# Expert layer of an audio tower: gate and up halves as one float32 product each, in place of three reduced products

## The chip, the cores and the metric

The kernel runs on one core of one Trainium2 chip. Times are device microseconds of one execution. Three runs of the kernel before took 439.95, 441.05 and 443.12 us; the median, 441.05 us, is what the changed kernel is compared with. The profile comes from one execution recorded by the hardware profiler.

## The reference, cut to what matters

The input is `x`, 8 sequences of 256 positions with 128 features. A gated recurrence gives `h` of 257 positions; attention over 8 heads is added; then the feed-forward layer is added, and this one holds the change:

```
gate_logits = xf @ gate_w + gate_b;  top-2 of 16 experts, weights cw
he = einsum('nd,edh->enh', xf, expert_w1) + expert_b1          # 16 experts and one shared, D=128, 2*I=192
g  = clip(he[..., ::2],  -gate_clamp, gate_clamp)              # the gate half
u  = clip(he[..., 1::2], -up_clamp,   up_clamp)                # the up half
te = g * sigmoid(g * alpha) * gate_scale * (u + up_shift)
y  = einsum('ne,end->nd', cw, einsum('enh,ehd->end', te, expert_w2) + expert_b2)
```

All experts are computed for all positions and weighted by `cw`. Inputs and results are float32.

## The kernel before, in words

**Tiling.** Features lie on the 128 partitions, positions along the free dimension. The 8 sequences are 4 units of two (`s` = 0, 1), each 258 columns wide (W; 257 positions and one of padding). The 17 layers of 96 inner features (16 experts and the shared one) are laid end to end and cut into 13 chunks (NF) of 128 features. A chunk `c` of a unit needs: a gate half and an up half (`half_`, L1091), a product that spreads the expert weights (`cw_`, L1111), clips (`clip_gate`, `clip_up`, L866 and L872), a tanh, `gated` (L878), two multiplications on VectorE or GpSimd, and a part of the down product (`down`, L1122), which is a float32 product of `w2` and `te`.

**The halves.** The weights of both halves were split once, in the setup, into a high part `w1h` (rounded to the reduced float32r kind by ScalarE, L548) and a low part `w1l` (VectorE, `low_weights`, L933 to L936), out of a staging area that lies in `pt` (L290). The normalised input `xn2` is split for each unit into `xh` (ScalarE, L618) and `xl` (VectorE, L864). Each half of a chunk is then three products for each of the two sequences, added up in one PSUM slot:

```
mm(o, w1h[:, k, c, :], xh[:, s, :], stop=False)
mm(o, w1h[:, k, c, :], xl[:, s, :], start=False, stop=False)
last = mm(o, w1l[:, k, c, :], xh[:, s, :], start=False)
```

A unit has 26 halves, the kernel 104, and so 624 such products.

**Order.** The units are software pipelined in five steps. In step -2 the recurrence (T) of unit 0 runs, in -1 the attention (A) of unit 0 beside the recurrence of unit 1, in two looped steps the feed-forward (F) of a unit beside A of the next and T of the one after, then F beside A, then F alone. In each step the pieces are sorted by hand-written times (`TIMES`, L73; `plan`, L126), and every engine issues its own pieces in that one order. No engine passes over a piece that waits. TensorE's results go through four PSUM slots (NSLOT) that are taken in the same order; `gbuf`, `ubuf` and `tbuf` have three places each (NB), `te` has eight.

**Around the change.** In its late part a step copies or splits `xn2` for the next F (`split`, L614 on ScalarE and L862 on VectorE); TensorE waits for `xl` before the first half of a unit (L1094) and, in the first looped step, for the whole setup of VectorE (L1096). ScalarE waits for that setup before it first writes `pt` in the attention of unit 0 (L607). SyncE loads `x`, constants, `w1`, `sel` and `w2` at the start (L379 to L384), and later writes queries and keys to memory and reads them back in another layout (`spill`, L396 to L410), which the attention of the next step needs.

Of the kernel before, what the change touches and what calls it, by code (L numbers as in the profile page):

```python
# [21 lines left out]
F32 = mybir.dt.float32  # L22
F32R = mybir.dt.float32r
# [4 lines left out]
P = 128  # L28
# [23 lines left out]
for _name, _n in (("wtok", 3 * P), ("btok", 3), ("cmat", P), ("omat", P), ("wq", P), ("wk", P), ("wv", P),  # L52
# [29 lines left out]
        "route": (12.16, 13.44, 13.84, 13.95, 14.05),  # L82
        "late": {"split": 14.98, "cwt": 15.0, "keep": 15.83},
        "token": (-0.27, 1.08, 1.46, 2.69, 3.78, 5.46, 6.46, 7.12, 7.66, 8.53),
# [10 lines left out]
        "route": (12.68, 13.66, 14.06, 14.17, 14.45),  # L95
        "late": {"split": 15.0, "cwt": 15.1, "keep": 16.01},
    },
# [10 lines left out]
        "route": (12.16, 13.23, 13.66, 14.06, 14.07),  # L108
        "late": {"split": 16.08, "cwt": 15.2, "keep": 15.29},
        "token": (-1.21, -1.19, -1.09, -1.0, -0.9, 0.41, 3.08, 4.57, 4.58, 8.65),  # L110
# [101 lines left out]
def build(nc, x_in, consts_in, sel_in, w1_in, w2_in, spill, out):  # L212
    ctx = ExitStack()
    with ctx:
# [9 lines left out]
        sel = sb("sel", [P, NF, P], F32R)  # L224
        w1h = sb("w1h", [P, 2, NF, P], F32R)
        w1l = sb("w1l", [P, 2, NF, P], F32R)
        w2 = sb("w2", [P, NF, P])
# [48 lines left out]

        xh = sb("xh", [P, 2, W], F32R)
        xl = sb("xl", [P, 2, W], F32R)
        cwt = sb("cwt", [P, 2, W], F32R)
# [9 lines left out]
        sel_stage = te[:, :, :, :].rearrange("p c s n -> p (c s n)")[:, 0:NF * P]  # L289
        w1_stage = pt[:, :, :, :].rearrange("p c h n -> p (c h n)")[:, 0:2 * NF * P]  # L290

        slot_mem = [ctx.enter_context(nc.psum_tensor(f"slot{i}", [P, 2, 512], F32)) for i in range(NSLOT)]

        def const(name):
# [15 lines left out]
        s_init, s_clear, s_hot = sem("constants_set"), sem("tiles_cleared"), sem("hot_rows_written")  # L310
        s_zero, s_high = sem("tiles_zeroed"), sem("high_weights")
        s_seta, s_setd = sem("act_setup"), sem("dve_setup")
        names = ("zmin zpos zabs ef ti tm ucw dlog wlog rmax half drel rfac gfac dec trm rar fin ed eq er "
                 "efin rg rr den term state rec es h1 rs1 rs2 qh kh vpad spill_q spill_k stack bq bk nm "
                 "nml rden h2n h2 xh xl cwl gtop gexp gclip uclip th gg te").split()
        S = {n: sem("r_" + n) for n in names}
# [54 lines left out]
        SMALL = 19  # L371
        SETUP = 10
        INIT = 4
# [3 lines left out]
        @block.sync  # L377
        def _(sp):
            sp.dma_start(xt[:, :, :], x_units[0]).then_inc(s_x, 16)  # L379
            sp.dma_start(cst[:, 0:NFIRST], consts_in[:, 0:NFIRST]).then_inc(s_first, 16)  # L380
            sp.dma_start(cst[:, NFIRST:], consts_in[:, NFIRST:]).then_inc(s_const, 16)
            sp.dma_start(w1_stage, w1_in).then_inc(s_w1, 16)
            sp.dma_start(sel_stage, sel_in).then_inc(s_sel, 16)
            sp.dma_start(w2[:, :, :], w2_in.rearrange("p (c n) -> p c n", n=P)).then_inc(s_w2, 16)  # L384

            def token(st, u, k):
                if k == 1 and u + 1 < UNITS:
                    released(sp, st, ("zh",))
                    sp.dma_start(xt[:, :, :], x_units[u + 1]).then_inc(s_x, 16)

            def project(st, u):

                for k, name in enumerate(("q", "k")):
                    ge(sp, name + "h", u + 1)
                    released(sp, st, (name,))
                    sp.dma_start(spill[u][2 * k:2 * k + 2].rearrange("k p s n -> p k s n"),  # L396
                                 (qhl, khl)[k][:, :, :, :].bitcast(F32)).then_inc(S["spill_" + name], 16)
                if st.kind == -2:
                    sp.wait_ge(s_zero, 1)
                ge(sp, "h2n", 2 * u)  # L400
                sp.wait_ge(S["spill_q"], 16 * (u + 1))
                for r, src in enumerate((0, 1, 0)):
                    sp.dma_start(qs[32 * r:32 * r + 32, :, :, :].bitcast(F32),  # L403
                                 spill[u][src].rearrange("(t p) s n -> p s t n", p=32)).then_inc(S["stack"], 16)
                sp.wait_ge(S["spill_k"], 16 * (u + 1))
                for r, src in enumerate((2, 2, 3)):
                    by_head = spill[u][src].rearrange("(t i p) s n -> i p s t n", i=2, p=16)
                    for i in range(2):
                        sp.dma_start(ks[32 * r + 16 * i:32 * r + 16 * i + 16, :, :, i, :].bitcast(F32), by_head[i])\  # L409
                          .then_inc(S["stack"], 16)  # L410

            def store(st, u):
# [93 lines left out]
        def _(act):  # L506
# [6 lines left out]
            def token(st, u, k):  # L513
# [22 lines left out]
                elif k == 5:  # L536
# [8 lines left out]
                    if st.kind == -2:  # L545
                        tables(SET_EXP_LN)
                        act.wait_ge(s_w1, 16)
                        a(w1h[:, :, :, :].rearrange("p k c n -> p (k c n)"), w1_stage, ACT.Copy).then_inc(s_high, 1)  # L548
                        act.wait_ge(s_sel, 16)
                        a(sel[:, :, :].rearrange("p c n -> p (c n)"), sel_stage, ACT.Copy).then_inc(s_high, 1)  # L550

# [49 lines left out]
            def st_(st, u, s, c, t):  # L601
                name = ("st", s, c, t)
                if (c, t) == (0, 0):
                    if s:
                        filled(act, st, ("pv", 0))
                    elif st.kind == -1:
                        act.wait_ge(s_setd, SETUP)  # L607
                    else:
                        ge(act, "h2n", 2 * u)
# [3 lines left out]

            def split(st, u):  # L614
                released(act, st, ("xc", 2))
                if st.kind != -1:
                    filled(act, st, ("u", NF - 1))
                a(xh[:, :, :], xn2[:, :, :], ACT.Copy).then_inc(S["xh"], 1)  # L618

# [59 lines left out]
            def clamps():  # L679
# [12 lines left out]
            run(act, {"token": token, "center": center, "variance": variance, "project": project, "mlast": mlast,  # L692
                      "plast": plast, "st": st_, "split": split, "route": route, "cwt": cwt_, "keep": keep,
                      "g": gate_half, "u": up_half, "cw": cw_, "out": out_})
# [3 lines left out]
        def _(dve):  # L698
# [36 lines left out]
            def token(st, u, k):  # L735
# [3 lines left out]
                if st.kind == -2 and k != 4:  # L739
                    mixer_products(v, dve, st, u, k)  # L740
                if st.kind == -2 and k == 9:
                    low_weights()

# [117 lines left out]

            def split(st, u):  # L862
                ge(dve, "xh", u + 1)
                v.tensor_tensor(xl[:, :, :], xn2[:, :, :], xh[:, :, :].bitcast(F32), ALU.subtract).then_inc(S["xl"], 1)  # L864

            def clip_gate(st, u, c):  # L866
# [65 lines left out]

            def low_weights():  # L933
                dve.wait_ge(s_high, 1)
                then(v.tensor_tensor(w1l[:, :, :, :].rearrange("p k c n -> p (k c n)"), w1_stage,
                                     w1h[:, :, :, :].rearrange("p k c n -> p (k c n)").bitcast(F32), ALU.subtract))  # L936

            for tile in (ks[0:KR, :, :, :, :], qs[KR:KR + H, :, :, N:W], bq[:, :, :], bk[:, :, :], cwt[:, :, N:W]):
# [9 lines left out]
            run(dve, {"token": token, "scale": scale, "project": project, "max": max_, "mtop": mtop, "norm": norm,  # L948
                      "gate": gate_, "route": route, "split": split, "clip_gate": clip_gate, "clip_up": clip_up,
                      "gated": gated, "cw": cw_, "add": add})  # L950
# [3 lines left out]
        def _(pe):  # L954
# [136 lines left out]
            def half_(st, u, c, k):  # L1091
                name = ("gu"[k], c)
                if (c, k) == (0, 0):
                    ge(pe, "xl", u + 1)  # L1094
                    if st.kind == 0:
                        pe.wait_ge(s_setd, SETUP)  # L1096
                take(pe, st, name)
                for s in range(2):
                    o = slot(st, name)[:, s, 0:W]
                    mm(o, w1h[:, k, c, :], xh[:, s, :], stop=False)  # L1100
                    mm(o, w1h[:, k, c, :], xl[:, s, :], start=False, stop=False)
                    last = mm(o, w1l[:, k, c, :], xh[:, s, :], start=False)
                fill(last, st, name)
# [7 lines left out]
            def cw_(st, u, c):  # L1111
# [3 lines left out]
                if c == 0:  # L1115
                    pe.wait_ge(s_high, 2)
                    ge(pe, "h2", u + 1)
# [108 lines left out]
```

## Time and profile before

| what | value |
|---|---|
| median of three runs | 441.05 us (439.95 to 443.12) |
| profiled execution | span 434.7 us from its first to its last instruction; its time beside that is not listed |
| mean granted TensorE clock | 0.870 of full speed |
| TensorE (PE) busy, matmuls | 334.7 us, 77% |
| TensorE weight loads (PEld) | 269.7 us, 62% |
| VectorE (DVE) busy | 322.2 us, 74% |
| ScalarE (ACT) busy | 243.9 us, 56% |
| GpSimd (POOL) busy | 157.3 us, 36% |

The median lies 6.4 us above the profiled span. Busy shares are averages over steps with different limits. A program's float32 product appears in the trace as two matmul records, each with a weight load of its own; a float32r product as one. Records overlap in time, so the duration of a record is not what it costs: the distance from one start to the next is. All matmuls but the transposes bear the line of a helper, L956, and are told apart by their tiles.

### The profile page before, as it was taken

The numbers are of one execution on the slowest core, as the hardware profiler recorded it, in microseconds if no ns is written. First come the engines' busy times: TensorE is split into PE (matmuls) and PEld (weight loads), VectorE is DVE, ScalarE is ACT, GpSimd is POOL, SyncE is SP. The second block draws the span as 40 slices with busy tenths as digits, with TensorE's granted clock in tenths as the row PEclk, the third lists the DMA queues.
The fourth block names the chain that finished last, engine by engine and source line by source line (L and its number), as shares of the span: only waits on it lengthen the run. The fifth ranks groups of instructions, "written<-read, shape, count | busy, mean of one in ns | idle before, by whom it ended". The sixth has DMA issues, their size and how long they took to land.

```text
span 434.7 us, 6229 instructions
## 1 busy us (share of the span) xinstructions
PE 334.7 (77%) x2160; PEld 269.7 (62%) x2160; DVE 322.2 (74%) x500; ACT 243.9 (56%) x412; POOL 157.3 (36%) x125
## 2 busy tenths in 40 slices
PE   4028089875787998997869998987799997778863
PEld 1015068554477685884658676967677786667752
DVE  7894577235488779696798599696884599697991
ACT  2647425543466755863666566834584685475541
POOL 1000751010054585341346466330242165163761
PEclk9658558987976999996987999998899999698995
DMA  7302900006600000029000000065000000000000
GB/s 283 155 0 99 169 1 2 2 0 171 98 0 2 0 2 2 0 99 147 24 0 0 0 0 0 0 178 90 2 0 2 2 0 2 19 8 0 1 2 24
DMA packets 12407, 17.21 MB, mean 40 GB/s; under 512 B 984, under 2 KB 9184, under 8 KB 12256
## 3 DMA queue, kind: packets, MB, share of 16 engines
q1 hardware_dynamic: 12384, 16.91, 15.9%
q8 instruction: 13, 0.21, 0.2%
q14 instruction: 10, 0.08, 0.1%
HBM read 11.63 MB, written 5.28 MB: 39 GB/s over the span
## 4 chain that ended last, share of the span: by engine, by line
PE 38%; DVE 36%; issue 8%; DMA 8%; ACT 4%; SPq 4%; POOL 1%; POOLq 0%; DVEq 0%; ACTq 0%
PE slot L956 37%; DVE tbuf L881 6%; DVE gbuf L869 5%; DMA ks<-spill 4%; DVE ubuf L875 4%; DVE mx L783 4%; DVE rden L798 2%; SPq L409 2%; DMA spill<-qhl 2%; DVE ubuf L891 2%; SPq L403 1%; DVE rmax L712 1%; DMA cst<-in_consts 1%; DVE zs L733 1%; DVE h2n L802 1%
## 5 line engine op out<-in xcount | busy, mean ns | idle before, releaser
L498 POOL TENSOR_TENSOR te<-tbuf,ubuf 128x516 f32<-128x516 f32 x52 | 71.6, 1378 | 70.1 <-DVE tbuf L881 52.5
L956 PE MATMUL slot<-xh,w1h 128*128 128x258 f32 x208 | 67.8, 326 | 6.9 <-DVE ubuf L891 5.0
L956 PE MATMUL slot<-te,w 128*128 128x258 f32 x208 | 53.8, 406 | 13.6 <-POOL te L498 13.6
L956 PE MATMUL slot<-xl,w1h 128*128 128x258 f32 x208 | 61.8, 297 | 0.0
L956 PE MATMUL slot<-xh,w1l 128*128 128x258 f32 x208 | 61.8, 297 | 0.0
L488 POOL TENSOR_TENSOR ubuf<-ubuf,cwb 128x516 f32<-128x516 f32 x24 | 33.7, 1403 | 76.6 <-ACT cwb L660 76.1
L956 PEld LDWEIGHTS slot<-te,w 128*128 128x128 f32 x208 | 40.0, 199 | 24.3 <-POOL te L498 18.0
L869 DVE TENSOR_SCALAR gbuf<-gbuf,fpar 128x516 f32<-128x516 f32 x52 | 48.0, 923 | 5.7 <-ACT gbuf L640 5.6
L783 DVE TENSOR_REDUCE mx<-slot 128x2 f32<-128x514 f32 x64 | 41.8, 686 | 13.0 <-PE slot L956 12.9
L956 PEld LDWEIGHTS slot<-xh,w1h 128*128 128x128 f32 x208 | 42.6, 205 | 12.2 <-DVE ubuf L891 5.6
L640 ACT ACTIVATE gbuf<-slot,cst 128x516 f32<-128x516 f32 x52 | 36.1, 694 | 19.9 <-PE slot L956 18.4
L881 DVE SCALAR_TENSOR_TENSOR tbuf<-tbuf,gbuf 128x516 f32<-128x516 f32 x52 | 46.8, 900 | 0.1
L956 PE MATMUL slot<-ks,qs 96*128 96x258 f32 x128 | 31.0, 355 | 18.3 <-DMA ks<-spill 16.2
L649 ACT ACTIVATE ubuf<-slot,fpar 128x516 f32<-128x516 f32 x52 | 35.9, 691 | 15.7 <-PE slot L956 15.6
L666 ACT ACTIVATE tbuf<-gbuf,fpar 128x516 f32<-128x516 f32 x52 | 37.7, 724 | 11.9 <-DVE gbuf L869 11.8
L612 ACT ACTIVATE pt<-slot 128x516 f32<-128x516 f32 x64 | 36.1, 602 | 12.9 <-PE slot L956 12.5
L956 PEld LDWEIGHTS slot<-xl,w1h 128*128 128x128 f32 x208 | 42.6, 205 | 0.9 <-issue 0.5
L956 PEld LDWEIGHTS slot<-xh,w1l 128*128 128x128 f32 x208 | 42.4, 204 | 0.0
L875 DVE TENSOR_SCALAR ubuf<-ubuf,fpar 128x516 f32<-128x516 f32 x52 | 38.9, 748 | 0.9 <-ACT ubuf L649 0.7
L956 PEld LDWEIGHTS slot<-ks,qs 96*128 96x128 f32 x128 | 23.8, 238 | 24.0 <-DMA ks<-spill 17.5
L428 POOL TENSOR_TENSOR xn<-zmin 128x512 f32<-128x512 f32 x3 | 4.1, 1362 | 87.4 <-DVE zmin L705 87.4
L956 PE MATMUL slot<-qs,ks 104*128 104x258 f32 x128 | 28.5, 324 | 8.0 <-DVE mx L783 5.7
(161 smaller groups left out, 643.2 us busy)
## 6 DMA issues: line engine op xcount, KB each, us to landing
qs<-spill SPq DMA_DIRECT2D x12, 258.0 KB, 4.4
ks<-spill SPq DMA_DIRECT2D x24, 129.0 KB, 5.8
spill<-qhl SPq DMA_DIRECT2D x4, 516.0 KB, 2.9
spill<-khl SPq DMA_DIRECT2D x4, 516.0 KB, 3.6
pt<-in_w SPq DMA_DIRECT2D x1, 1664.0 KB, 9.5
xt<-in_x SPq DMA_DIRECT2D x4, 256.0 KB, 4.3
out<-osb SPq DMA_DIRECT2D x8, 128.0 KB
te<-in_sel SPq DMA_DIRECT2D x1, 832.0 KB, 11.1
```

The source lines that it names most:

```text
L409: sp.dma_start(ks[32 * r + 16 * i:32 * r + 16 * i + 16, :, :, i, :].bitcast(F32), by_head[i])\
L488: g.tensor_tensor(ubuf[:, c % NB, :, :], ubuf[:, c % NB, :, :], cwb[:, :, :], ALU.mult).then_inc(S["ucw"], 1)
L498: g.tensor_tensor(te[:, c % NTE, :, :], tbuf[:, c % NB, :, :], ubuf[:, c % NB, :, :], ALU.mult)\
L612: release(a(pt[:, c, 2 * t:2 * t + 2, :], scores, ACT.Exp, scale=SCORE_SCALE), st, name)
L640: release(a(gbuf[:, c % NB, :, :], slot(st, ("g", c))[:, :, 0:W], ACT.Identity, bias=par[:, B1G, c:c + 1]), st, ("g", c))
L649: release(a(ubuf[:, c % NB, :, :], slot(st, ("u", c))[:, :, 0:W], ACT.Identity, bias=fpar[:, UB, c:c + 1]), st, ("u", c))
L666: a(tbuf[:, c % NB, :, :], gbuf[:, c % NB, :, :], ACT.Tanh, scale=fpar[:, HA, c:c + 1])\
L783: release(v.tensor_reduce(mx[:, s, c, 2 * t:2 * t + 2], slot(st, name)[:, :, 0:N], AX_X, ALU.max), st, name)
L869: v.tensor_scalar(gbuf[:, p, :, :], gbuf[:, p, :, :], fpar[:, GHI, c:c + 1], fpar[:, GLO, c:c + 1], ALU.min, ALU.max).then_inc(S["gclip"], 1)
L875: v.tensor_scalar(ubuf[:, p, :, :], ubuf[:, p, :, :], fpar[:, UHI, c:c + 1], fpar[:, ULO, c:c + 1], ALU.min, ALU.max).then_inc(S["uclip"], 1)
L881: v.scalar_tensor_tensor(tbuf[:, p, :, :], tbuf[:, p, :, :], 1.0, gbuf[:, p, :, :], ALU.add, ALU.mult)\
L956: return nc.tensor.matmul(out_, lhsT, rhs, start=start, stop=stop, **k)
```

## The change

`w1h` and `w1l` become one float32 tile `w1`, loaded directly by the same DMA; `xh` and `xl` become one float32 tile `xf`, a plain copy of `xn2` by ScalarE. Each half is one float32 product for each sequence instead of three float32r products. Rounding of the weights (ScalarE), the low parts (VectorE) and the waits that belong to them go. The tables of times keep their values; the entry `split` is named `copy`.

```diff
-        w1h = sb("w1h", [P, 2, NF, P], F32R)
-        w1l = sb("w1l", [P, 2, NF, P], F32R)
+        w1 = sb("w1", [P, 2, NF, P])
...
-            sp.dma_start(w1_stage, w1_in).then_inc(s_w1, 16)
+            sp.dma_start(w1[:, :, :, :].rearrange("p k c n -> p (k c n)"), w1_in).then_inc(s_w1, 16)
...
                         tables(SET_EXP_LN)
-                        act.wait_ge(s_w1, 16)
-                        a(w1h[:, :, :, :].rearrange("p k c n -> p (k c n)"), w1_stage, ACT.Copy).then_inc(s_high, 1)
                         act.wait_ge(s_sel, 16)
-                        a(sel[:, :, :].rearrange("p c n -> p (c n)"), sel_stage, ACT.Copy).then_inc(s_high, 1)
+                        a(sel[:, :, :].rearrange("p c n -> p (c n)"), sel_stage, ACT.Copy).then_inc(s_round, 1)
...
-                    elif st.kind == -1:
-                        act.wait_ge(s_setd, SETUP)
...
-                a(xh[:, :, :], xn2[:, :, :], ACT.Copy).then_inc(S["xh"], 1)
+                a(xf[:, :, :], xn2[:, :, :], ACT.Copy).then_inc(S["xf"], 1)
...
-                if st.kind == -2 and k == 9:
-                    low_weights()
...
-            def split(st, u):
-                ge(dve, "xh", u + 1)
-                v.tensor_tensor(xl[:, :, :], xn2[:, :, :], xh[:, :, :].bitcast(F32), ALU.subtract).then_inc(S["xl"], 1)
...
-            def low_weights():
-                dve.wait_ge(s_high, 1)
-                then(v.tensor_tensor(w1l[:, :, :, :].rearrange("p k c n -> p (k c n)"), w1_stage,
-                                     w1h[:, :, :, :].rearrange("p k c n -> p (k c n)").bitcast(F32), ALU.subtract))
...
                 if (c, k) == (0, 0):
-                    ge(pe, "xl", u + 1)
+                    ge(pe, "xf", u + 1)
                     if st.kind == 0:
-                        pe.wait_ge(s_setd, SETUP)
+                        pe.wait_ge(s_w1, 16)
                 take(pe, st, name)
                 for s in range(2):
-                    o = slot(st, name)[:, s, 0:W]
-                    mm(o, w1h[:, k, c, :], xh[:, s, :], stop=False)
-                    mm(o, w1h[:, k, c, :], xl[:, s, :], start=False, stop=False)
-                    last = mm(o, w1l[:, k, c, :], xh[:, s, :], start=False)
+                    last = mm(slot(st, name)[:, s, 0:W], w1[:, k, c, :], xf[:, s, :])
                 fill(last, st, name)
```

## Rows read from the trace of the kernel before

**Rows 1.** The page: busy time by engine; chain that ended last, by engine

```profile
PE 334.7 (77%) x2160; PEld 269.7 (62%) x2160; DVE 322.2 (74%) x500; ACT 243.9 (56%) x412; POOL 157.3 (36%) x125
...
PE 38%; DVE 36%; issue 8%; DMA 8%; ACT 4%; SPq 4%; POOL 1%; POOLq 0%; DVEq 0%; ACTq 0%
```

**Rows 2.** TensorE in order of time (start, length, count), full clock: one half

```profile
186.43 0.28 PE L956 MATMUL slot<-xh,w1h 128*128 128x258 f32 x1
...
187.14 1.31 PE L956 MATMUL slot<-cst,xn 128*128 128x16 f32 x10
```

**Rows 3.** The same view at half clock: one half and what follows

```profile
137.77 0.42 PE L956 MATMUL slot<-xh,w1h 128*128 128x258 f32 x1
...
139.06 0.63 PE L956 MATMUL slot<-qs,ks 104*128 104x258 f32 x2
```

**Rows 4.** The same view: float32 products of 258 columns, full clock

```profile
152.56 1.04 PE L956 MATMUL slot<-cwt,cst 128*128 128x258 f32 x4
153.43 3.65 PE L956 MATMUL slot<-te,w 128*128 128x258 f32 x16
156.73 0.47 PE L956 MATMUL slot<-xh,w1h 128*128 128x258 f32 x1
```

**Rows 5.** The same view: float32 products of 258 columns, half clock

```profile
391.03 1.92 PE L956 MATMUL slot<-cwt,cst 128*128 128x258 f32 x4
392.74 4.08 PE L956 MATMUL slot<-te,w 128*128 128x258 f32 x16
```

**Rows 6.** w1l instructions in TensorE's chain stretches: stretch, length, PE busy (x), ..., clock

```profile
127.02:129.95 2.93, 0.84 (x2) 0.66 (x2) 0.00 (x0) 0.50 0.00 0
...
173.95:191.64 17.69, 3.40 (x12) 2.27 (x12) 0.00 (x0) 1.00 0.00 1
204.05:208.58 4.53, 0.57 (x2) 0.38 (x2) 0.00 (x0) 0.80 0.61 103
...
267.20:281.72 14.52, 3.42 (x12) 2.27 (x12) 0.00 (x0) 1.00 0.00 0
...
311.69:315.64 3.95, 1.51 (x4) 1.18 (x4) 0.00 (x0) 0.57 0.00 0
320.01:329.21 9.20, 1.14 (x4) 0.76 (x4) 0.00 (x0) 1.00 0.01 2
...
389.12:397.82 8.70, 1.96 (x6) 1.37 (x7) 0.00 (x0) 0.80 0.00 0
```

**Rows 7.** Stretches, all: PE, PEld, DVE, ACT, POOL busy (x), clock

```profile
174.00:193.60 19.60, 19.60 (x121) 17.78 (x122) 15.58 (x27) 16.31 (x27) 7.87 (x6) 1.00 0.06 21
...
320.00:346.00 26.00, 25.20 (x245) 19.75 (x245) 13.63 (x22) 14.89 (x26) 7.50 (x5) 1.00 0.01 2
346.00:390.00 44.00, 35.85 (x221) 31.02 (x218) 38.12 (x62) 28.73 (x50) 20.27 (x15) 0.92 0.02 7
```

**Rows 8.** Setup in order of time, all engines (idle before an instruction in brackets)

```profile
22.04 2.98 ACT L548 ACTIVATE w1h<-pt 128x3328 fp32r<-128x3328 f32 x1
...
28.77 3.62 DVE L935 TENSOR_TENSOR w1l<-pt,w1h 128x3328 fp32r<-128x3328 f32 x1
...
31.03 0.60 ACT L557 ACTIVATE stat<-slot 128x516 f32<-128x516 f32 x1 [4.53 <-PE slot L956]
...
35.58 0.69 DVE L749 TENSOR_TENSOR xn<-slot,stat 128x516 f32<-128x516 f32 x1 [3.19 <-PE slot L956]
```

**Rows 9.** VectorE in order of time, end of the first looped step

```profile
202.13 0.69 DVE L864 TENSOR_TENSOR xl<-xn,xh 128x516 fp32r<-128x516 f32 x1
```

**Rows 10.** TensorE in order of time: the first half of the next unit

```profile
207.03 0.68 PE L956 MATMUL slot<-xh,w1h 128*128 128x258 f32 x1
```

**Rows 11.** TensorE in order of time: an idle stretch in an attention opening

```profile
134.59 0.80 PE L956 MATMUL slot<-qs,ks 104*128 104x258 f32 x2 [2.23 <-DVE mx L783]
```

**Rows 12.** The chain in order of time (start, us, what): one piece

```profile
216.04 1.73 PE slot L956 x6
```

**Rows 13.** The stretch around that piece, columns as in rows 7

```profile
216.00:219.60 3.60, 3.43 (x15) 2.60 (x15) 2.45 (x5) 1.71 (x3) 1.79 (x3) 0.53 0.00 0
```

More of the change, by code:

```diff
@@ L82 @@
         "route": (12.16, 13.44, 13.84, 13.95, 14.05),
-        "late": {"split": 14.98, "cwt": 15.0, "keep": 15.83},
+        "late": {"copy": 14.98, "cwt": 15.0, "keep": 15.83},
         "token": (-0.27, 1.08, 1.46, 2.69, 3.78, 5.46, 6.46, 7.12, 7.66, 8.53),
@@ L95 @@
         "route": (12.68, 13.66, 14.06, 14.17, 14.45),
-        "late": {"split": 15.0, "cwt": 15.1, "keep": 16.01},
+        "late": {"copy": 15.0, "cwt": 15.1, "keep": 16.01},
     },
@@ L108 @@
         "route": (12.16, 13.23, 13.66, 14.06, 14.07),
-        "late": {"split": 16.08, "cwt": 15.2, "keep": 15.29},
+        "late": {"copy": 16.08, "cwt": 15.2, "keep": 15.29},
         "token": (-1.21, -1.19, -1.09, -1.0, -0.9, 0.41, 3.08, 4.57, 4.58, 8.65),
@@ L275, in build @@
         cwp = sb("cwp", [P, CH, P])
-        xh = sb("xh", [P, 2, W], F32R)
-        xl = sb("xl", [P, 2, W], F32R)
+        xf = sb("xf", [P, 2, W])
         cwt = sb("cwt", [P, 2, W], F32R)
@@ L289, in build @@
         sel_stage = te[:, :, :, :].rearrange("p c s n -> p (c s n)")[:, 0:NF * P]
-        w1_stage = pt[:, :, :, :].rearrange("p c h n -> p (c h n)")[:, 0:2 * NF * P]
         slot_mem = [ctx.enter_context(nc.psum_tensor(f"slot{i}", [P, 2, 512], F32)) for i in range(NSLOT)]
@@ L310, in build @@
         s_init, s_clear, s_hot = sem("constants_set"), sem("tiles_cleared"), sem("hot_rows_written")
-        s_zero, s_high = sem("tiles_zeroed"), sem("high_weights")
+        s_zero, s_round = sem("tiles_zeroed"), sem("sel_rounded")
         s_seta, s_setd = sem("act_setup"), sem("dve_setup")
@@ L314, in build @@
                  "efin rg rr den term state rec es h1 rs1 rs2 qh kh vpad spill_q spill_k stack bq bk nm "
-                 "nml rden h2n h2 xh xl cwl gtop gexp gclip uclip th gg te").split()
+                 "nml rden h2n h2 xf cwl gtop gexp gclip uclip th gg te").split()
         S = {n: sem("r_" + n) for n in names}
@@ L371, in build @@
         SMALL = 19
-        SETUP = 10
+        SETUP = 9
         INIT = 4
@@ L612, in st_, with copy @@
                 release(a(pt[:, c, 2 * t:2 * t + 2, :], scores, ACT.Exp, scale=SCORE_SCALE), st, name)
-            def split(st, u):
+            def copy(st, u):
                 released(act, st, ("xc", 2))
@@ L692, in _ @@
             run(act, {"token": token, "center": center, "variance": variance, "project": project, "mlast": mlast,
-                      "plast": plast, "st": st_, "split": split, "route": route, "cwt": cwt_, "keep": keep,
+                      "plast": plast, "st": st_, "copy": copy, "route": route, "cwt": cwt_, "keep": keep,
                       "g": gate_half, "u": up_half, "cw": cw_, "out": out_})
@@ L860, in route @@
                     done(v.tensor_tensor(cwp[:, :, 32:32 + NE], cw[:, :, :], cwp[:, :, 0:NE], ALU.subtract))
-            def split(st, u):
-                ge(dve, "xh", u + 1)
-                v.tensor_tensor(xl[:, :, :], xn2[:, :, :], xh[:, :, :].bitcast(F32), ALU.subtract).then_inc(S["xl"], 1)
             def clip_gate(st, u, c):
@@ L948, in _ @@
             run(dve, {"token": token, "scale": scale, "project": project, "max": max_, "mtop": mtop, "norm": norm,
-                      "gate": gate_, "route": route, "split": split, "clip_gate": clip_gate, "clip_up": clip_up,
+                      "gate": gate_, "route": route, "clip_gate": clip_gate, "clip_up": clip_up,
                       "gated": gated, "cw": cw_, "add": add})
@@ L1115, in cw_ @@
                 if c == 0:
-                    pe.wait_ge(s_high, 2)
+                    pe.wait_ge(s_round, 1)
                     ge(pe, "h2", u + 1)
```

## The prediction

> **What bounds the kernel now.** I first read the page: TensorE is busy for 334.7 us and VectorE for 322.2 us of 434.7, and the chain that ended last lies 38% on the one and 36% on the other [rows 1]. So there are two bounds that alternate, and an edit of TensorE's work is paid in some places and hidden in others. The busy sums can't say where. I then read TensorE in order of time, to price a half by the distance between starts and not by the lengths of overlapping records, and last the chain in order of time, with the instructions of one weight tile counted in each stretch that the chain gives to TensorE [rows 6].
>
> **The price of a half.** At full clock the six float32r products of a half start at 186.43 and what follows at 187.14: 0.71 us, 0.118 each [rows 2]. At half clock (1.2 GHz of 2.4) a half takes from 137.77 to 139.06, 1.29 us [rows 3]. The changed half is two float32 products of 128x128 by 258 columns, which are four records. The kernel has the same form in its down products and in the bias part of them. Four such records go from 152.56 to 153.43, 0.87 us, and sixteen from 153.43 to 156.73, 0.206 each or 0.82 for four [rows 4]. I take 0.87, because a half is also a group of four. At half clock four go from 391.03 to 392.74, 1.71 us [rows 5]. So the change makes each half longer on TensorE, by 0.87 - 0.71 = 0.16 us at full clock (0.11 by the sixteen) and by 1.71 - 1.29 = 0.42 us at half clock. Six instructions become four, but each takes close to twice as long.
>
> A reduced product reads its operands once and a float32 product more often: two records of 0.21 us against one of 0.118 are a ratio of 3.6 [rows 2, 4]. The Trainium skill (FP8 and Floating Point Precision, TensorE Precision Notes) counts a true float32 product as four passes through the array. By an estimate from that rule, four passes against three reduced ones would make a half a third longer, 0.24 us instead of 0.16 at full clock, and the sum below would be about 1.8 us larger. The rows show that a float32 pass is a little shorter than a reduced one, so I stay with the rows.
>
> **How many halves lie on the path.** Each half has two products with w1l, so their count divided by two is the count of halves. In TensorE's stretches of the chain there are: 2 of them in 127.02 to 129.95, and two more stretches of that kind (2.53 us each, at 134.59 and 227.84); 12 in 173.95 to 191.64 and 12 in 267.20 to 281.72; 2 in 204.05 to 208.58, and three more stretches with 2 each at full clock (220.40, 303.30, 331.52); 4 in 311.69 to 315.64; 4 in 320.01 to 329.21 and 4 in one more like it (339.37); and 6 in 389.12 to 397.82 [rows 6]. That is 6 + 24 + 8 + 4 + 8 + 6 = 56, or 28 halves of the 104. Their clocks: three halves at 0.50; two at 0.57, where I count 1.5 as half clock; three at 0.80, where I count one. So 5.5 halves are slow and 22.5 fast. The term is 22.5 x 0.16 + 5.5 x 0.42 = 3.6 + 2.3 = **5.9 us longer**.
>
> That these stretches have no second chain just beside them shows in the busy times: in 174.0 to 193.6 TensorE is busy for all 19.60 us and VectorE for 15.58, in 320 to 346 VectorE only for 13.63 of 26 [rows 7]. VectorE can't become the bound there until TensorE is much shorter, and it gets longer.
>
> **The other 76 halves** I cost at nothing. What hides them is VectorE's own queue: in 346 to 390 it is busy for 38.1 us and TensorE for 35.9 of 44 [rows 7], and TensorE's idle pieces in the attention openings, such as 2.23 us before 134.59 [rows 11], take up the extra of the halves issued ahead of them. If the cover is gone, each costs 0.16, or 0.42 at half clock.
>
> **What is removed.** ScalarE's rounding of the weights takes 2.98 us from 22.04 and ends, with the rounding of sel behind it, before ScalarE sits idle for 4.53 us waiting for TensorE; VectorE's w1l takes 3.62 us from 28.77, and VectorE sits idle for 3.19 us after it, waiting for TensorE too [rows 8]. TensorE in turn waits there for what VectorE made before w1l. Both bring nothing; the bounds are 0 and, were the idle not there, a gain of 3.6. For each of four units VectorE's subtraction goes, 0.69 us at 202.13, done at 202.82, while TensorE begins its next half at 207.03 [rows 9, 10]: 4.2 us of slack, so nothing; the upper bound is 4 x 0.69 = 2.8 if all of it were queue time that others wait for. ScalarE's copy stays and takes as long. The load of w1 keeps its place in SyncE's queue, its size and its number; no other DMA is moved, except that queries and keys are written out as much later as TensorE projects them. TensorE's wait for the setup becomes one for a load that SyncE issues at the start, and TensorE comes to it over 100 us later, in the first looped step. ScalarE's wait ahead of the first attention goes, and there it waits for TensorE's scores anyway.
>
> **Sum:** 441.05 + 5.9 = **447.0 us**, 1.3% slower. Against the profiled execution it is 434.7 + 5.9 = 440.6 of span; the median stands 6.35 us above the span, and I carry that over unchanged.
>
> **Rivals.** One kernel time can be told from another by about 1%, that is 436.6 to 445.5.
>
> *The cover is wider than the chain says.* Some of the 28 halves have slack of a VectorE chain just beside them, above all where the two engines alternate. Sure are the ones where TensorE is busy throughout: 12 halves in the two stretches of 12 products, and 5 in 320 to 346 [rows 6, 7]. 17 x 0.16 = 2.7, so 443.8. For it: VectorE is busy nearly as long as TensorE; the subtractions that go give it 0.7 us a step. Against it: where the chain runs through TensorE in the openings, VectorE was idle and waiting.
>
> *The clock comes back (ends faster).* The place is the openings of attention. After TensorE idles (2.23 us before 134.59 [rows 11]) its stretches run at 0.50 or 0.57 of full clock. The longer products fill part of that idle time, by three halves at 0.16, or 0.5 us, before such a gap. If that keeps the clock at full, what was at half clock on the chain halves: 2.93 + 2.53 + 2.53 in three stretches, 86% of 3.95, 40% of 8.70 and of 4.53 [rows 6], and the piece of 1.73 us at a clock of 0.53 [rows 12, 13], 18.4 us in all, so 9.2 saved. All 28 halves then cost 0.16, 4.5 us: 441.05 - 9.2 + 4.5 = 436.3. It decides from the point where over half of those 18 us regain the clock. Against it: 0.5 us out of gaps of 2 us is little, and VectorE, which TensorE waits for there, isn't faster. The Trainium skill (TensorE: Matmul & The Clock Gate, What's actually happening) says that activity releases the throttle, so that a longer float32 product would be a help to the clock; that rule stands behind this rival, and the trace agrees as far as the fall of the clock follows idle stretches.
>
> *The cover gives way.* A half that comes 0.16 to 0.42 us later also delays a score product behind it, VectorE's maximum, and TensorE's next wait for it, and more of the openings falls to half clock. If half of the other 76 halves come to the path at 0.16, that is 38 x 0.16 = 6.1 more: 453. For it: VectorE is busy 74% only [rows 1], so it has no unbroken cover. Against it: TensorE's idle pieces.
>
> That the change doesn't do what it says is no case of its own: the form of product is the one that the down products already have [rows 4].
>
> **Chances.** The sum, 443 to 451: 0.57. Wider cover, 443.8: 0.22. Clock back, 436.3: 0.11. Cover gives way, 453: 0.10. Of the sum's own range about a fifth lies under 445.5. So slower by over 1%: 0.8 x 0.57 + 0.10 = 0.56. Within 1%: 0.2 x 0.57 + 0.22 + 0.04 = 0.37. Faster by over 1%: 0.07, most of the clock case. The range goes from 439.5, which takes in wider cover with a part of the clock's gain, to 453, and leaves out most of the clock case and what lies beyond 453, under 2 in 10.
>
> **What would show it.** In the trace of the changed kernel: 416 matmul records of xf and w1 instead of 624, four of a half spaced over 0.87 us at full clock and 1.71 at half; TensorE busy for about 104 x 0.16 = 17 us more; the stretch that was 174 to 191.6 longer by about 1 us; VectorE's busy time lower by 3.6 + 2.8 us; no change of the first 55 us. The sum is wrong if a half takes 0.24 us more, if the mean granted clock leaves 0.87 by over 0.02 either way, or if the steps lengthen while TensorE still idles in them as before.

## The result, and the profile after

Twenty runs of each kernel: 441.01 us before (434.96 to 444.37), **443.93 us after** (439.74 to 448.52). The ratio is 1.0097, interval 1.0064 to 1.013, so 4.3 us slower (2.8 to 5.7), just under the 1% that I had set as the bound. The ratio leaves out runs over 1.5% above the fastest of their kernel, seven before and two after; the medians of all runs differ by 2.9 us only. Forecast were 447.0 and 5.9 us slower, so 5.9 lies just above the interval.

The page of the changed kernel: span, busy time by engine, chain by engine, and the groups of the halves and of the down product.

```profile
span 439.2 us, 5806 instructions
PE 344.1 (78%) x1952; PEld 266.1 (61%) x1952; DVE 318.0 (72%) x495; ACT 241.5 (55%) x411; POOL 156.8 (36%) x125
...
PE 47%; DVE 27%; issue 8%; DMA 8%; ACT 5%; SPq 3%; POOL 1%; POOLq 0%; DVEq 0%; ACTq 0%
...
L938 PE MATMUL slot<-xf,w 128*128 128x258 f32 x416 | 113.8, 404 | 5.3 <-DVE ubuf L878 3.8
...
L938 PE MATMUL slot<-te,w 128*128 128x258 f32 x208 | 53.0, 402 | 12.3 <-POOL te L495 12.3
```

624 records of halves have become 416, and TensorE is busier by 9.4 us against [rows 1], where 17 were forecast. VectorE's busy time fell by 4.2 us, where 6.4 were forecast: its clip of the up half took 790 ns instead of 748, 2.2 us for the 52 of them, for a reason that no run shows. The chain has moved from 38% TensorE and 36% VectorE to 47% and 27%. The records of the halves now look like those of the down product, 404 and 402 ns, as the argument needed.

TensorE in order of time, one half and what follows it, at full clock:

```profile
182.47 1.03 PE L938 MATMUL slot<-xf,w 128*128 128x258 f32 x4
183.34 1.03 PE L938 MATMUL slot<-h,cst 128*128 128x258 f32 x4
```

The half takes 183.34 - 182.47 = 0.87 us, where the half of [rows 2] took 0.71. For the place of [rows 2] the price was right: the same half takes 0.88 in the changed kernel (185.33 to 186.21). In other places the difference is smaller. A half with the down product ahead of it and the `cw_` product behind it goes from 4.55 to 4.60 us in all (178.43 to 182.98, and 177.00 to 181.60), and a half with the float32 products behind it from 2.58 to 2.62 (175.85 to 178.43, and 174.38 to 177.00). Why the neighbours matter is not shown. What a half costs on the path is best read from the whole pieces of the chain that lie on TensorE (start, us, what). The two pieces with six halves each, before and changed:

```profile
173.95 17.69 PE slot L956 x108
```

```profile
172.32 18.38 PE slot L938 x96
```

```profile
267.20 14.52 PE slot L956 x88
```

```profile
267.11 15.21 PE slot L938 x76
```

Both grew by 0.69 us, where about 1 was forecast, that is **0.115 us for a half and not 0.16**. The second profile of the changed kernel has 18.39 and 15.22, and five_last, five_pipe and awake_last below, whose looped steps are unchanged, have 17.69 or 17.70 and 14.52. The pieces with the five other halves of fully busy stretches grew by 0.27, 0.15 and 0.29 (9.20, 6.10 and 6.74 to 9.47, 6.25 and 7.03). All 17 together cost 2.1 us, 0.12 each, where 2.7 were forecast.

The setup of the changed kernel, with the idle before an instruction in brackets; these two lines answer to the last two of [rows 8]:

```profile
30.92 0.60 ACT L552 ACTIVATE stat<-slot 128x516 f32<-128x516 f32 x1 [7.40 <-PE slot L938]
```

```profile
35.47 0.70 DVE L740 TENSOR_TENSOR xn<-slot,stat 128x516 f32<-128x516 f32 x1 [6.73 <-PE slot L938]
```

ScalarE sits idle for 7.40 us instead of 4.53, VectorE for 6.73 instead of 3.19. The difference, 2.87 and 3.54 us, is nearly all of the removed 2.98 and 3.62: the work went and idle time took its place, with the next instruction starting 0.11 us earlier.

The span as stretches between TensorE's fixed points (the transposes of the expert weights and of the first maxima). Columns: stretch, length, PE, PEld, DVE, ACT, POOL busy (x), clock, DMA. In each kernel: the main parts of the two looped steps and of the third, then the last step; then the openings of the second and third. First the kernel before, then the changed one, then the changed one in a second profile.

```profile
123.16:201.66 78.50, 70.11 (x477) 58.25 (x477) 65.39 (x100) 48.40 (x81) 40.90 (x31) 0.90 0.12 29
216.04:294.77 78.73, 67.81 (x477) 55.85 (x477) 66.35 (x100) 48.20 (x81) 40.58 (x31) 0.93 0.11 28
305.56:374.55 68.99, 60.01 (x446) 49.29 (x445) 52.41 (x87) 41.38 (x67) 26.54 (x19) 0.94 0.00 1
374.55:428.95 54.40, 42.49 (x248) 36.53 (x249) 44.08 (x51) 30.08 (x53) 27.10 (x19) 0.91 0.02 6
...
201.66:216.04 14.38, 12.62 (x65) 9.77 (x65) 8.99 (x19) 10.30 (x20) 2.20 (x2) 0.85 0.39 53
294.77:305.56 10.79, 9.77 (x58) 8.79 (x59) 7.42 (x17) 5.64 (x13) 0.00 (x0) 0.85 0.39 68
```

```profile
121.79:200.84 79.05, 68.98 (x432) 53.97 (x433) 66.55 (x100) 48.17 (x82) 40.62 (x31) 0.97 0.12 29
215.75:295.57 79.82, 69.77 (x432) 54.97 (x433) 66.52 (x100) 48.13 (x82) 40.60 (x31) 0.95 0.11 27
308.81:379.34 70.53, 62.82 (x401) 49.28 (x401) 52.34 (x87) 41.65 (x67) 26.49 (x19) 0.96 0.00 1
379.34:433.46 54.12, 45.02 (x197) 36.95 (x197) 43.21 (x50) 30.55 (x53) 26.97 (x19) 0.91 0.02 6
...
200.84:215.75 14.91, 13.36 (x57) 9.97 (x57) 8.39 (x18) 10.23 (x20) 2.20 (x2) 0.83 0.30 48
295.57:308.81 13.24, 11.84 (x50) 9.98 (x51) 7.24 (x16) 5.85 (x13) 0.00 (x0) 0.65 0.42 60
```

```profile
126.67:205.92 79.25, 69.38 (x432) 54.22 (x432) 66.48 (x100) 48.24 (x82) 40.54 (x31) 0.96 0.12 28
220.62:300.46 79.84, 69.83 (x432) 54.91 (x433) 66.52 (x100) 48.16 (x82) 40.60 (x31) 0.95 0.11 27
313.55:384.04 70.49, 62.81 (x402) 49.35 (x401) 52.36 (x87) 41.70 (x67) 26.49 (x19) 0.96 0.00 1
384.04:438.12 54.08, 44.99 (x197) 36.91 (x197) 43.18 (x50) 30.58 (x53) 26.97 (x19) 0.91 0.02 6
```

Three main parts get longer, by 0.55 to 0.75, 1.1 and 1.5 us; the last step gets shorter by 0.3. The opening of the third step shows +2.45, but that is mostly not the change: the chain of the openings runs through a DMA, whose landing differs from one execution to the next, and unchanged openings of the third step took 10.79, 11.99, 12.44 and 13.26 us (before, and awake_last, five_last and awake_open below). The piece of the chain that ends in that DMA (start, us), for before, changed, changed again, and a kernel below whose opening has no changed instruction:

```profile
293.36 5.75 DMA ks<-spill
```

```profile
294.05 6.93 DMA ks<-spill
```

```profile
298.75 7.02 DMA ks<-spill
```

```profile
294.77 7.04 DMA ks<-spill
```

### The profile page after: what moved, and what is told of

It is laid out like the page before. It is cut to its first block, busy times and chain, and to the rows that moved or that the text cites. A ratio compares the mean times of both kernels' runs of the same rounds, so it can differ in the third digit from the quotient of the medians.

```text
span 439.2 us, 5806 instructions
## 1 busy us (share of the span) xinstructions
PE 344.1 (78%) x1952; PEld 266.1 (61%) x1952; DVE 318.0 (72%) x495; ACT 241.5 (55%) x411; POOL 156.8 (36%) x125
## 4 chain that ended last, share of the span: by engine, by line
PE 47%; DVE 27%; issue 8%; DMA 8%; ACT 5%; SPq 3%; POOL 1%; POOLq 0%; DVEq 0%; ACTq 0%
PE slot L938 46%; DMA ks<-spill 4%; DVE tbuf L868 4%; DVE gbuf L856 3%; DVE ubuf L862 3%; DVE mx L774 3%; SPq L406 2%; DVE rmax L705 2%; DVE rden L789 2%; DMA spill<-qhl 1%; DVE ubuf L878 1%; ACT tbuf L659 1%; DMA cst<-in_consts 1%; ACT ubuf L642 1%; DVE gl L819 1%
## 5 line engine op out<-in xcount | busy, mean ns | idle before, releaser
L938 PE MATMUL slot<-xf,w 128*128 128x258 f32 x416 | 113.8, 404 | 5.3 <-DVE ubuf L878 3.8
L938 PEld LDWEIGHTS slot<-xf,w 128*128 128x128 f32 x416 | 77.7, 200 | 18.7 <-DVE ubuf L878 4.4
L938 PE MATMUL slot<-ks,qs 96*128 96x258 f32 x128 | 33.1, 375 | 18.1 <-DMA ks<-spill 14.8
L862 DVE TENSOR_SCALAR ubuf<-ubuf,fpar 128x516 f32<-128x516 f32 x52 | 41.1, 790 | 0.9 <-ACT ubuf L642 0.7
L938 PE MATMUL slot<-qs,ks 104*128 104x258 f32 x128 | 30.8, 341 | 8.6 <-DVE mx L774 6.7
L938 PEld LDWEIGHTS slot<-qs,ks 104*128 104x128 f32 x128 | 22.5, 212 | 12.3 <-DVE mx L774 7.1
L789 DVE RECIPROCAL rden<-slot 128x258 f32<-128x258 f32 x8 | 14.1, 1766 | 20.8 <-PE slot L938 20.8
L938 PE MATMUL slot<-cwt,sel 128*128 128x258 f32 x104 | 27.6, 354 | 1.7 <-DVE rden L791 1.0
L938 PE MATMUL slot<-h,cst 128*128 128x258 f32 x32 | 11.2, 484 | 19.0 <-DVE h L459 17.3
```

Of the source, the lines that this page charges most:

```text
L789: v.reciprocal(rden[:, :], slot(st, name)[:, 1, 0:W]).then_inc(S["rden"], 1)
L862: v.tensor_scalar(ubuf[:, p, :, :], ubuf[:, p, :, :], fpar[:, UHI, c:c + 1], fpar[:, ULO, c:c + 1], ALU.min, ALU.max).then_inc(S["uclip"], 1)
L938: return nc.tensor.matmul(out_, lhsT, rhs, start=start, stop=stop, **k)
```

## The experiments

All were timed beside the kernel before on the same chip. The edits of the first three are in `half_`, in the place of its three products.

**A fourth product (four_products).**

```diff
+                    mm(o, w1l[:, k, c, :], xl[:, s, :], start=False, stop=False)
                     last = mm(o, w1l[:, k, c, :], xh[:, s, :], start=False)
```

> The kernel before with a fourth float32r product (low weights by low x) in each half: a half takes 0.95 us of TensorE at full clock instead of 0.71, +0.24, and about +0.43 at half clock. Theory A (28 of 104 halves lie on TensorE's part of the chain): 22.5 x 0.24 + 5.5 x 0.43 = 7.8 us longer than before, about 449. Rival B (VectorE covers all but the 17 halves of the stretches where TensorE is busy throughout): 17 x 0.24 = 4.1 us longer, 445. Rival C (half of all other halves come to the path too): 66 halves x 0.24 = 16 us longer, 457.

Measured: 448.52 against 440.48 us, ratio 1.0204 (1.015 to 1.0258), 9.0 us longer (6.6 to 11.4); the medians differ by 8.0. Theory A's 7.8 holds; 4.1 and 16 fall.

**Two products (two_products).**

```diff
-                    mm(o, w1h[:, k, c, :], xl[:, s, :], start=False, stop=False)
-                    last = mm(o, w1l[:, k, c, :], xh[:, s, :], start=False)
+                    last = mm(o, w1h[:, k, c, :], xl[:, s, :], start=False)
```

> The kernel before without the product of low weights and high x (left out of the computation): a half takes 0.47 us instead of 0.71. Theory A: 28 halves on the path, at most 28 x 0.24 = 6.7 us shorter, less where VectorE becomes the bound once TensorE is shorter; I expect 4 us shorter, 437. Rival B (VectorE is just beside the chain everywhere): 2 us shorter or less. Rival C (66 halves on the path): over 10 us shorter.

Measured: 435.54 against 440.48 us, 4.9 us shorter by the medians. The six runs lie between 428.45 and 437.84 us, and no ratio was given for them. So 4.9 is between A's ceiling of 6.7 and the 4 that I expected, and C's 10 is unlikely, but B's 2 is not excluded. With half lengths of 0.47, 0.71 and 0.95 us at full clock the medians are 435.5, 440.5 and 448.5: about 20 us for each us of a half downwards and 33 upwards. That fits a number of exposed halves that grows as halves get longer, but with this spread it is not shown.

**One float32 product with all the removed work kept (all_work_kept), and the changed kernel again (after_again).**

```diff
-                    mm(o, w1h[:, k, c, :], xh[:, s, :], stop=False)
-                    mm(o, w1h[:, k, c, :], xl[:, s, :], start=False, stop=False)
-                    last = mm(o, w1l[:, k, c, :], xh[:, s, :], start=False)
+                    last = mm(o, w1h[:, k, c, :].bitcast(F32), xh[:, s, :].bitcast(F32))
```

> The kernel before with only its three products of a half replaced by one float32 product of the high parts (the low parts are left out of the result); all that the change removes is still done: rounding of the weights, low weights, VectorE's subtraction for x, the waits. Theory A (what was removed lay off the path): equal to the changed kernel, 1.010 of before. Rival D (the removed work gave something back, up to 4 x 0.69 us of subtractions and 3.6 us of setup): 2 to 6 us slower than the changed kernel.

> The changed kernel once more beside the others: 4.3 us above the kernel before (ratio 1.010). It is here so that the one with all work kept can be compared with it on one chip.

Measured: with all work kept 445.79 us, ratio 1.0132 (1.0082 to 1.0182); the changed kernel 444.2 us, ratio 1.0113 (1.0061 to 1.0164); both against 440.48. The two differ by 0.8 us (ratios) to 1.6 us (medians), less than the intervals can tell from nothing, but they alone don't exclude rival D's 2. The trace is finer. With the work kept, the same stretches are, in the order of the fences above:

```profile
127.51:207.03 79.52, 69.60 (x432) 54.36 (x432) 66.60 (x100) 48.24 (x82) 40.56 (x31) 0.96 0.12 28
221.50:301.30 79.80, 69.77 (x433) 54.77 (x433) 66.53 (x100) 48.13 (x82) 40.54 (x31) 0.95 0.10 26
314.40:384.84 70.44, 62.76 (x402) 49.23 (x401) 52.39 (x87) 41.65 (x67) 26.49 (x19) 0.95 0.00 1
384.84:438.85 54.01, 44.88 (x196) 36.81 (x197) 43.79 (x51) 30.55 (x53) 26.97 (x19) 0.91 0.02 6
```

79.52, 79.80, 70.44 and 54.01 stand against 79.25, 79.84, 70.49 and 54.08, and the two openings took 14.47 and 13.10 against 14.70 and 13.09: nothing came back there from what was removed. For the setup the idle rows above say the same, to 0.11 us. The product's form makes the slowdown of these stretches.

**Two extra products in one step only (five_last, five_pipe).**

```diff
+                    if st.kind == LOOPED + 1:   # five_pipe: st.kind == LOOPED
+                        mm(o, w1l[:, k, c, :], xl[:, s, :], start=False, stop=False)
+                        mm(o, w1l[:, k, c, :], xl[:, s, :], start=False, stop=False)
                     last = mm(o, w1l[:, k, c, :], xh[:, s, :], start=False)
```

> The kernel before with two more float32r products in each half of the last step alone (feed-forward with no attention beside it): +0.48 us a half for 26 halves, 12.4 us of TensorE. Theory A: 3 halves of that step lie on the chain, about one at half clock: 2 x 0.48 + 0.86 = 1.8 us longer. Rival E (the exposed share is the same everywhere, 28 of 104): 7 x 0.48 = 3.4 us longer.

> The same two extra products, in the step before it alone (feed-forward beside the last attention), again 26 halves: Theory A: 8 halves of that step lie on the chain, 1.5 of them at half clock: 6.5 x 0.48 + 1.5 x 0.86 = 4.4 us longer. Rival E (the same share everywhere): 3.4 us longer. The difference between this kernel and the one with the extra products in the last step is 2.6 us by A and none by E.

Measured against 439.15 us: in the last step 440.44, ratio 1.0025 (0.9985 to 1.0064), 1.1 us longer (-0.7 to 2.8); in the step before it 445.93, ratio 1.0174 (1.0123 to 1.0224), 7.6 us longer (5.4 to 9.8). Equal shares everywhere, 3.4 and 3.4, lie outside both intervals. The lengths in the traces, five_last (all but the last row free of extra products) and then five_pipe (extra products in its first row alone):

```profile
125.63:203.99 78.36, 66.51 (x476) 54.94 (x477) 66.61 (x100) 48.14 (x81) 40.56 (x31) 0.96 0.12 29
218.01:296.24 78.23, 66.52 (x476) 54.84 (x476) 66.52 (x100) 48.12 (x81) 40.55 (x31) 0.96 0.11 27
308.68:378.00 69.32, 60.92 (x445) 50.28 (x445) 51.87 (x87) 41.49 (x67) 26.56 (x19) 0.93 0.00 1
378.00:433.00 55.00, 50.45 (x352) 47.62 (x353) 43.43 (x51) 30.79 (x53) 27.38 (x19) 0.97 0.02 6
...
296.24:308.68 12.44, 10.45 (x58) 10.06 (x59) 7.77 (x17) 5.70 (x13) 0.00 (x0) 0.73 0.45 63
```

```profile
307.31:381.29 73.98, 67.45 (x534) 57.89 (x533) 50.67 (x86) 41.54 (x67) 26.28 (x19) 0.99 0.00 1
381.29:437.05 55.76, 44.60 (x248) 38.78 (x249) 44.09 (x51) 30.43 (x53) 27.10 (x19) 0.87 0.02 6
```

The third step's main part goes from 69.32 to 73.98, 4.7 us, where A said 4.4 for the step; the last step only from 54.40 to 55.00. So the order is A's: the step before the last pays far more. The size is not: A's 4.4 lies below the interval of the timed 7.6, and this expectation missed. In the profile the last step of five_pipe, which has no extra product, is 1.4 us longer than before (55.76) at a clock of 0.87 instead of 0.91. That need not come from the extra products: awake_open below, with nothing changed in its last two steps, has 56.01 at 0.87. The rest of the difference stays open. The rows of five_last also give a second reading of unchanged main parts, 78.36, 78.23 and 69.32, and of the third opening: 12.44, with its DMA landing in 7.04 us, where the profile before the change had 10.79 with 5.75.

**Dummy products at the ends of the feed-forwards (awake_before, awake_after).** `awake(o, n)` issues n float32 products of 250 columns to `o[:, 1, 260:510]`, which nobody reads.

```diff
 def down:
                 for c in range(begin, end):
+                    if b == len(BURSTS) - 1 and c >= NF - 2:
+                        awake(slot(st, name), 1 if c == NF - 2 else 4, False)
                     ge(pe, "te", NF * u + c + 1)
 def cwt_:
                 take(pe, st, name)
+                awake(slot(st, name), 2, True)
                 ge(pe, "cwl", SMALL * (u + 1))
```

> The kernel before with float32 dummy products of 250 columns (to unused PSUM columns) in TensorE's idle places at the end of each feed-forward: one and four ahead of the last two chunks of the down product, two ahead of the transposes of the expert weights. If the idle of about 2 us there is what sends TensorE to half clock, the transposes and the recurrence products behind it run at full clock: 2.4 + 3.2 us of them per step, about 1.5 to 2 us less in each of three steps where TensorE is the bound there, 3 us shorter in all at best. Rival F: the next attention waits for its DMA anyway, or the dummies delay the real products: no change or 1 us longer.

> The same dummy products in the changed kernel: by the first theory 3 us shorter than the changed kernel (ratio to before 1.003), by rival F still 1.010 or more.

Measured against 439.15 us: on the kernel before 436.97, ratio 0.9963 (0.9924 to 1.0002); on the changed one 442.24, ratio 1.0066 (1.0016 to 1.0117). Both are 1.4 to 2.2 us shorter than their bare kernel (ratios and medians), of the 3 expected, and neither by more than the intervals allow for chance. In the trace the opening of the second step ran at a clock of 1.00 and took 13.53 and 13.21 us, against 14.38 and 14.91 in the bare kernels. Three more profiles in which that opening is unchanged have 13.66 to 14.02 at 0.88 to 0.90, so on the kernel before the gain there is 0.1 to 0.9 us.

**Dummies in the last step, in the openings, and all together (awake_last, awake_open, awake_all, awake_all_after).**

```diff
 def cw_:        (awake_last)
+                if st.kind == LOOPED + 1 and c == 3:
+                    last = awake(slot(st, name), 5)
                 fill(last, st, name)
 def max_:       (awake_open)
+                if st.kind == 0 and (s, c, t) == (1, 1, 0):
+                    last = awake(slot(st, name), 3)
                 fill(last, st, name)
 def mlast:      (awake_open)
+                if st.kind == 0 and s == 0:
+                    awake(slot(st, name), 3)
                 released(pe, st, ("max", s, 1, PAIRS - 1))
```

> The kernel before with five float32 dummy products of 250 columns (to unused PSUM columns), only in the last step, behind the fourth product that spreads the expert weights, where TensorE is then idle for 2.88 us and later runs at half clock for some 4 us. Theory G (in the changed kernel the last step is 0.3 us shorter and not 0.7 longer because its longer halves keep the clock at full there): the clock of 390 to 394 goes from 0.57 to 1.0 and the last step, 54.4 us from the transposes of the expert weights on, gets 1 to 1.8 us shorter. Rival H (the idle has nothing to do with that clock, or VectorE sets the pace there anyway): same length within 0.3 us.

> The kernel before with dummy products in the openings of the two looped steps alone: three in the waits for VectorE's maxima ahead of the first transposes of the maxima, three behind one score product just ahead of the idle 2.2 to 3.5 us. The clock rival of the prediction: the stretches at 0.50 there come back to full clock, 7.4 us of chain pieces in the first and 4.3 in the second, 3 to 5 us shorter in all. Theory A with VectorE just beside: the clock comes back, but the time falls by under 2 us, since VectorE is busy for about 90% of these openings.

> The kernel before with all three sets of dummy products (end of each feed-forward, openings, last step). If they add up: 2.2 us of the first set as measured, 1 to 1.8 of the last step, 1 to 3 of the openings: 4 to 6 us shorter than before, ratio 0.987 to 0.991. Rival: the gains overlap or are taken back by DMA landings, ratio 0.995.

> The changed kernel with all three sets of dummy products. Its last step already runs at full clock, so nothing is to be had there; the end of each feed-forward gives 2 us as measured. By theory G the distance to the kernel before with the same dummies is larger than the 4.3 us of the bare pair: about 5.5 to 6 us, the sum of the prediction without the clock's gift. By rival H it stays 4.3.

Measured against 438.93 us:

| kernel | median, us | ratio (interval) |
|---|---|---|
| awake_last | 437.13 | 0.9955 (0.9917 to 0.9992) |
| awake_open | 440.03 | 1.0035 (0.999 to 1.0079) |
| awake_all | 432.34 | 0.9852 (0.9805 to 0.99) |
| awake_all_after | 440.13 | 1.0055 (1.0015 to 1.0095) |

*awake_last* bears out theory G's cause: filling the idle brings the clock back. The stretch behind the idle place in the last step (same columns as above), for before, changed, awake_last and, as a warning, four_products:

```profile
389.55:395.55 6.00, 6.00 (x26) 5.21 (x25) 5.55 (x7) 1.99 (x3) 2.56 (x2) 0.72 0.00 0
```

```profile
394.34:400.34 6.00, 5.29 (x24) 4.63 (x25) 6.00 (x9) 2.77 (x5) 2.90 (x2) 1.00 0.00 0
```

```profile
389.68:395.68 6.00, 5.94 (x33) 5.37 (x34) 6.00 (x9) 2.13 (x4) 2.91 (x2) 1.00 0.00 0
```

```profile
399.45:405.45 6.00, 5.60 (x26) 5.15 (x27) 6.00 (x9) 2.47 (x4) 2.92 (x2) 0.72 0.00 0
```

With the idle filled, the clock there is 1.00 instead of 0.72 and the last step takes 53.27 us instead of 54.40. In the same place, 15 us behind the start of the last step, five_last has 1.00 too: its extra products leave TensorE no idle in the 7 us ahead of it. Awake_open, five_pipe and awake_before, with unchanged halves and the idle left open, have 0.51, 0.72 and 0.80. The changed kernel has 1.00 there in both of its profiles, and so has all_work_kept, though the idle place, 2.80 us, is hardly shorter than the 2.88 before. But awake_after, with the same halves, fell to 0.72 in its last step, and so did four_products, whose halves are longer still. So the clock's return is shown, and that filling the idle brings it; that the longer halves as such bring it is not shown.

*awake_open* missed. The main parts of its looped steps did fall, to 77.33 and 77.18 us from 78.36 and 78.23, but the opening of the third step ran at 0.57 and took 13.26, and the last step took 56.01. Neither holds a dummy. What was gained in one place was lost in another; whether the dummies did that is not shown, since five_pipe's last step, equally unchanged, took 55.76.

*awake_all* is the best version, faster than the kernel before by 1.5% (1.0 to 2.0); of the 29 runs of the kernel before only two, 433.29 and 433.89, lie below its slowest, 434.21. Its stretches, in the order used above, and those of awake_all_after:

```profile
126.81:204.17 77.36, 68.60 (x497) 56.14 (x497) 66.61 (x100) 48.08 (x81) 40.56 (x31) 1.00 0.12 31
216.79:293.81 77.02, 71.12 (x497) 58.82 (x497) 65.27 (x100) 48.30 (x81) 40.96 (x31) 0.96 0.11 27
307.04:375.62 68.58, 61.78 (x460) 51.38 (x459) 51.70 (x87) 41.38 (x67) 26.60 (x19) 0.98 0.00 1
375.62:426.95 51.33, 43.15 (x269) 37.52 (x269) 44.19 (x51) 30.14 (x53) 27.12 (x19) 1.00 0.02 6
```

```profile
124.18:203.27 79.09, 72.73 (x452) 57.58 (x452) 66.50 (x100) 48.24 (x82) 40.53 (x31) 0.98 0.12 29
216.31:295.32 79.01, 72.72 (x452) 57.58 (x452) 66.50 (x100) 48.17 (x82) 40.56 (x31) 0.98 0.11 27
309.64:378.84 69.20, 63.48 (x415) 50.17 (x415) 51.90 (x87) 41.57 (x67) 26.70 (x19) 1.00 0.00 1
378.84:430.23 51.39, 45.30 (x217) 37.93 (x217) 43.26 (x50) 30.11 (x53) 26.96 (x19) 1.00 0.02 6
```

With both near full clock (0.96 to 1.00) the changed product costs 1.7 + 2.0 + 0.6 + 0.1 = 4.4 us in these stretches, and 1.5 more in the openings of the second and third steps (12.62 and 13.23 against 13.04 and 14.32; in the third both fell, to 0.87 and 0.76): 5.9. The first opening goes 0.4 us the other way (19.43 and 19.00). Timed, the medians differ by 7.8 us and the means by 7.3; from the spread of the 6 and 12 runs I estimate 5.5 to 9.1 for the means. G's 5.5 to 6 is at the lower edge and H's 4.3 outside; some 1.5 to 2 us of it the two traces don't show. But G had expected the difference in the last step, and there it is 0.06 us: the number came near for another reason. The three sets together bring more than the sum of the parts: in the last step of awake_all the clock is 1.00 to the end, 51.33 us, where awake_before, whose last 8.4 us ran at 0.80, took 54.44.

## Why the prediction was right, and where it was off

- **Price of a half:** right for the place that I read, 0.87 against 0.71 us, but too high for the path. There 17 halves cost 0.12 each at full clock and not 0.16: the difference depends on the neighbours, and in one piece I find 0.04 to 0.17. At 0.12 the fast part of the sum, 22.5 halves x 0.16 = 3.6 us, would be 2.7. A third more by pass counts, 0.24, is off further. The sixteen records, 0.82, came near with 0.11, but by a flaw in the reading: the record that ended them was a reduced product, and such a record starts early behind a float32 one (0.68 us behind four records at 182.98, where a float32 product starts 0.87 behind). The same sixteen in the changed kernel, with a float32 product behind them, take 3.49 us (177.00 to 180.49), 0.218 each and 0.87 for four.
- **Removed work:** right. It turned into idle time in the setup, and keeping it changed no main part by over 0.4 us.
- **28 halves on the path:** right in kind, as four_products and the order of five_last and five_pipe show; the size of five_pipe missed. By stretches, taking the unchanged main parts from five_last: +0.8, +1.6 and +1.2 us for the means of the two changed profiles (79.15, 79.83, 70.51), where the 28 halves gave 1.8, 1.5 and 1.5. Some halves that I had at nothing do pay, but little. The parts of the two looped steps that hold no counted half, 146.82 to 173.95 and 240.08 to 267.20, last 27.13 and 27.12 us before and 27.29 and 27.29 changed, although more of their chain now runs through TensorE. Those two parts are about half of the growth of its share of the chain, from 38% to 47%. Openings of the second and third steps: 0.4 to 0.8 and 0.7 (13.17 against 12.44), forecast 0.3 in all; the third can't be told from the spread of unchanged ones. Last step: -0.3 against the profile before, forecast +0.7; the two other unchanged last steps, 55.76 and 56.01, would make it -1.7 and -1.9. The sum, 3.6 + 0.6 + 0.7 - 0.3 = 4.6, is near the timed 4.3 and would be 3.0 at the least with those two. Four halves and not three lie in the pieces at 0.80 of [rows 6]; the sum counts one of them as slow either way.
- **The other term that was mis-sized** is the slow part of the sum, 5.5 halves x 0.42 = 2.3 us. I took the half clocks of one execution as fixed. In the first looped step the stretch behind 127.02, at 0.50 in [rows 6], runs at 1.00 in the changed kernel, but also in five_last, five_pipe and awake_last, where nothing is changed: that was the execution's luck. In the last step, where I had counted 0.74 us, the clock stays at full, and at full clock the step as a whole hides the halves (51.39 against 51.33 us in the pair with dummies, though the chain piece with these three halves grew from 7.04 to 7.50). This is the mechanism of the clock rival, in one place out of several and at a small part of its price. The Trainium skill (TensorE: Matmul & The Clock Gate, What's actually happening) has activity release the throttle; awake_last agrees, with 0.72 turned into 1.00.
- **Wider cover (443.8)** hit the number best, for another reason: its 17 halves gave 2.1 us and not 2.7, and they were not the only ones that paid. That my stated range held is partly luck of this kind: a price that was too high, half clocks that didn't stay, and small costs that I had left out.
- **From span to time:** I carried over 6.35 us. The changed profile has 439.2 us of span at 441.28 us of time, 2.1 apart, and the recorded runs of the kernel before are as far apart (440.55 us of time at 438.4 of span). So the profiled execution before took about 436.8, some 4 us faster than its median, with an early landing in the third opening. The difference of spans, 4.5, agreed with that of the times only because the changed profile lay 2.7 us below its median too.

## What to carry to other kernels

Price a changed product by the distance between starts of the same form elsewhere in the trace, but among the neighbours that it will have: a single half said 0.16 us, whole pieces of the chain 0.12. Count how many of the changed ones lie in the stretches that the chain gives to their engine; price and count together came out a third too high here, and the work removed from idle engines was worth nothing. Before one profile is compared with another, find how far an unchanged stretch moves between executions: the main parts moved by up to 0.5 us, the last step by 1.6, the third opening by 2.5. A half clock seen in one profile is not a property of the kernel: price what lies there at both clocks, and keep the difference for the range. Where an engine idles for 2 to 3 us ahead of a stretch that it bounds, filling the idle can be worth more than the change itself: here 1.5%, with the three sets of dummies together.

## What I had not expected

- A float32 product costs 0.43 us of TensorE for 258 columns and three float32r products 0.36: the split into high and low parts is the faster way to the same end, in spite of its six weight loads for a half against four.
- The same unchanged opening took 10.79 us in one execution and 12.44 in another, with a DMA that landed in 5.75 and in 7.04 us; the unchanged last step took 54.40, 55.76 and 56.01 us.
- Three sets of dummy products brought 2, 2 and -1 us alone (each at the edge of what the runs can tell) and 6.6 together.
